# Moving six steps within the hand-written order of VectorE and ScalarE in a three-part decoder block

## The chip, the cores and the metric

The kernel runs on one core of a Trainium2 chip. A core has five engines that run side by side, each with its own queue of instructions in program order: TensorE (PE in the profile; its weight loads are PEld), VectorE (DVE), ScalarE (ACT), GpSimd (POOL) and SyncE (SP), which issues the transfers. They meet through semaphores alone. The metric is the time of one execution on the device, in microseconds.

## The reference, cut to what matters

A batch of 16 sequences of 256 tokens with 128 features goes through self-attention, cross-attention and a linear feed-forward pair, each followed by a residual sum and a layer norm.

```python
def _L0_attn_ref(x, gamma, w_q, w_kv, null_kv, q_scale, k_scale, w_out):   # 16 heads of 64
    xn = (x - mu) * jax.lax.rsqrt(var + LN_EPS) * gamma
    q, k, v = xn @ w_q, xn @ w_kv ...           # k, v preceded by 2 null keys and values
    q = _l2norm(q) * q_scale
    k = _l2norm(k) * k_scale
    sim = jnp.einsum('bhid,bhjd->bhij', q, k) * ATTN_SCALE
    sim = sim + dist[None, None] * slopes[None, :, None, None]
    sim = jnp.where(causal_mask[None, None], neg, sim)
    attn = jax.nn.softmax(sim, axis=-1)
    out = jnp.einsum('bhij,bhjd->bhid', attn, v)
    return out.transpose(0, 2, 1, 3).reshape(b, n, HEADS * DIM_HEAD) @ w_out
...
x = _layernorm(x + _L0_attn_ref(x, ...), axis=-1)
x = _layernorm(x + _L0_xattn_ref(x, ctx_1024, ...), axis=-1)   # 16 heads of 8, 64 keys
x = _layernorm(x + _L0_ffn_ref(x, W1, b1, W2, b2), axis=-1)    # 8 weight groups, no activation
```

## The kernel before

One loop over the 16 sequences, with an order written out by hand for each engine in a function `iteration(i, w, g)`. A sequence is two tiles of 128 tokens (t = 0 and 1). Iteration i holds work on five sequences at once, so that each engine finds something to do: the scores, probabilities and outputs of self-attention for i; values, turned queries and keys, and the second half of their norms for i + 1; layer norm and projection for i + 2 (the layer norm's last step already for i + 3); cross-attention for i - 1; feed-forward for i - 2. The flags a, c, d, e, f, p say whether there is such a sequence (a and p: i + 1, f: i + 2, d: i + 3, c: i - 1, e: i - 2). w is true in odd iterations, in which PE also merges the two feed-forward weights of the next group.

The steps that the change and the prediction touch:

- **Scores of tile 1.** PE writes them in 8 chunks of two heads (L555). DVE adds the position bias and takes the row minimum head by head (`mask_scores`, L1030), ACT takes the exponential (`exponentials`, L1350). After chunk 7 DVE makes the null shift (L1036), ACT `null_exponentials` (L1355), DVE `denominators` (L1043 to L1047: sum, reciprocal rden, null probabilities). Then POOL multiplies the probabilities by rden (`norm_probs`, L1578, 4 instructions for tile 0, 8 for tile 1), PE turns them into psT (`turn_probs`, chunks 0 to 11, L577), DVE or ACT copies them to SBUF (`copy_pT`: DVE chunks 0, 2, 6, 8, 10, ACT the others), PE weighs the values (`weigh_values`, L600), ACT copies the result (`copy_aoT`, L1336) and PE joins the heads (`join_heads`, L610).
- **Norms of queries and keys.** ACT squares the projected rows (L1316), DVE sums them (`sum_squares`, L986, and `floor_squares`, L992), ACT gives a first value (`qk_seed`), and DVE's `norms` makes one Newton step: three instructions, L879, L881 and L883, of 32 columns, the last one into rn. POOL's `norm_qk` (L1569) multiplies the 1024 query and 1024 key columns by it, in two instructions. PE turns the result (`turn_qk`, L537), DVE copies queries (`copy_qT`, L1020), ACT keys.
- `null_scores` (L1002, L1006, L1008) makes the two null keys' scores out of rn of both tiles. `ln1_end` is the Newton step of the first layer norm and its two products (L879 to L892, on ln_small and xn).
- `cross_denominators` (L1095, L1097): the sum xden and its reciprocal xrden, for which POOL's `norm_cross` (L1585) waits.
- `copy_x2T` (L1405, written into the buffer x1T): ACT's copy of the turned x2, for which PE's `feed_forward` (L704) waits.
- `copy_qk` (L1308): ACT's copies of the 8 projected chunks of i + 2 from the two psJ banks.

POOL's own order in an iteration: x1 and x2 plus bias, norm_probs(i, 0), norm_qk(i + 1, 0), spread_values (vexp, L1604), norm_probs(i, 1), spread_keys (kexp, L1594), norm_cross(i - 1), norm_qk(i + 1, 1). Each writes and reads SBUF.

```python
            def norms(n, t):
                dve.wait_ge(qkseed_ready, NT * n + t + 1)
                need(dve, qk_normed, 2 * NT * (n - 1) + 2 * (t + 1) if n else 0)
                newton(seedq[:, t, :], ssq[:, t, :], newt[:, t, :], rn[:, t, :], 0.5 * SEED_SCALE).then_inc(rn_ready, 1)
```

Of the kernel before, what the change touches and what calls it, by code (L numbers as in the profile page):

```python
# [113 lines left out]
def program(nc, x, ctxT, gamma, w_q, w_kv, wqT, wvT, wout, nk, nvT, q_scale, k_scale,  # L114
            xwq, xwk, xwv, xbq, xbk, xbv, xwoT, xbo, w1b, w2T, b2, ident_in, dist_in, nullbias_in,
            hmask_in, hmask2_in, out):
    with ExitStack() as ctx:  # L117
# [737 lines left out]
        def _(dve):  # L855
# [117 lines left out]
            def ln1_end(n):  # L973
                ln_end("ln1", xin1 if n == 1 else xin, xn, (0, 1), n + 1).then_inc(xn_ready, 1)
# [19 lines left out]
# [4 lines that stand above are left out]
# [43 lines left out]
            def denominators(b, t):  # L1041
                dve.wait_ge(pn_ready, NT * b + t + 1)
                steps.mark(dve.tensor_reduce(den[:, t, :], dparts[:, t], AX.X, ALU.add))  # L1043
                steps.wait(dve)
                dve.reciprocal(rden[:, t, :], den[:, t, :]).then_inc(rden_ready, 1)  # L1045
                dve.wait_ge(rden_ready, NT * b + t + 1)
                dve.tensor_tensor(pnn[:, t, :].rearrange("p (h n) -> p h n", n=NULLS), dparts[:, t, :, 1:1 + NULLS],  # L1047
                                  rden[:, t, :].unsqueeze(2).broadcast_to([P, H, NULLS]),
                                  ALU.mult).then_inc(pnn_ready, 1)
# [117 lines left out]
            def iteration(i, w, g):  # L1167
                d, f, a, c, e, p = stages(i)
                if e:
                    add_y2(i - 2)  # L1170
                    ln3_begin(i - 2)
                need(dve, probsT_ready, PC * (i - 1) + TILE_PC[0])
                mask_scores(i, 0, (0, 1))
                if e:
                    ln3_end(i - 2)
                mask_scores(i, 0, (2, 3))
                null_shift(i, 0)
                if p:
                    sum_squares(i + 1, 1, 0)
                need(dve, probsT_ready, PC * i)  # L1180
                for k in range(8):
                    mask_scores(i, 1, (k,))
                    if k == 1:
                        if p:
                            sum_squares(i + 1, 1, 1)
                            floor_squares(1)
                        denominators(i, 0)
                    if k == 3:
                        if e:
                            add_h2(i - 2)  # L1190
                        copy_pT(i, 0)
                    if k == 5:
                        copy_pT(i, 2)
                null_shift(i, 1)
                if e:
                    ln4_end(i - 2)
                denominators(i, 1)
                if c:
                    cross_shift(i - 1, 0)
                    cross_shift(i - 1, 1)  # L1200
                if f:
                    split_xnT(i + 2)
                if d:
                    ln1_begin(i + 3)
                if c:
                    cross_shift(i - 1, 2)
                add_y(i, 0)
                if c:
                    cross_shift(i - 1, 3)
                copy_pT(i, 6)  # L1210
                if p:
                    norms(i + 1, 1)
                if c:
                    cross_denominators(i - 1, 0)
                if a:
                    copy_qT(i + 1, 0)
                copy_pT(i, 8)
                if c:
                    cross_denominators(i - 1, 1)
                if a:  # L1220
                    copy_qT(i + 1, 1)
                if f:
                    sum_squares(i + 2, 0, 0)
                copy_pT(i, 10)
                if f:
                    sum_squares(i + 2, 0, 1)
                    floor_squares(0)
                if a:
                    null_scores(i + 1)
                if d:  # L1230
                    ln1_end(i + 3)
                add_y(i, 1)
                ln2_begin(i)
                if a:
                    copy_qT(i + 1, 2)
                ln2_end(i)
                if f:
                    norms(i + 2, 0)
                if a:
                    copy_qT(i + 1, 3)  # L1240
# [23 lines left out]
        def _(act):  # L1264
# [88 lines left out]
            def null_exponentials(b, t):  # L1353
                act.wait_ge(nulld_ready, NT * b + t + 1)
                act.activation(dparts[:, t, :, 1:1 + NULLS], nulld[:, t, :].rearrange("p (h n) -> p h n", n=NULLS),  # L1355
                               ACT.Exp).then_inc(pn_ready, 1)
# [92 lines left out]
            def iteration(i, w, g):  # L1449
                d, f, a, c, e, p = stages(i)  # L1450
                if e:
                    ln_seed("ln3", (0, 1), i - 1)
                if c:
                    copy_x1T(i - 1)
                if a:
                    copy_v(i + 1, 0)
                exponentials(i, 0, (0, 1))
                if a:
                    copy_v(i + 1, 1)
                if c:  # L1460
                    copy_xqT(i - 1)
                exponentials(i, 0, (2,))
                if e:
                    copy_x2T(i - 2)
                exponentials(i, 0, (3,))
                null_exponentials(i, 0)
                exponentials(i, 1, (0, 1, 2))
                if a:
                    copy_v(i + 1, 2)
                exponentials(i, 1, (3,))  # L1470
                if a:
                    copy_v(i + 1, 3)
                if p:
                    qk_seed(i + 1, 1)
                copy_pnT(i, 0)
                copy_pT(i, 1)
                if e:
                    ln_seed("ln4", (0, 1), i - 1)
                exponentials(i, 1, (4, 5))
                copy_aoT(i, 0, 0)  # L1480
                copy_pT(i, 3)
                exponentials(i, 1, (6, 7))
                null_exponentials(i, 1)
                copy_aoT(i, 0, 1)
                if i == 0:
                    context_kv()
                if c:
                    cross_exponentials(i - 1, 0)
                copy_pT(i, 4)
                if d:  # L1490
                    ln_seed("ln1", (0, 1), i + 4)
                copy_pnT(i, 1)
                copy_pT(i, 5)
                if f:
                    copy_qk(i + 2, 0)
                if c:
                    cross_exponentials(i - 1, 1)
                if f:
                    copy_qk(i + 2, 1)
                if w:  # L1500
                    copy_w12raw(g)
                copy_pT(i, 7)
                if a:
                    copy_kT(i + 1, 0)
                if f:
                    copy_qk(i + 2, 2)
                    square_qk(i + 2, 0, 0)
                copy_aoT(i, 1, 0)
                copy_pT(i, 9)
                if a:  # L1510
                    copy_kT(i + 1, 1)
                if w:
                    copy_w12(g)
                if f:
                    copy_qk(i + 2, 3)
                    square_qk(i + 2, 0, 1)
                copy_pT(i, 11)
                if f:
                    copy_qk(i + 2, 4)
                copy_aoT(i, 1, 1)  # L1520
                if c:
                    copy_xpT(i - 1, 0)
                    copy_xpT(i - 1, 1)
                ln_seed("ln2", (0, 1), i + 1)
                if f:
                    copy_qk(i + 2, 5)
                if a:
                    copy_kT(i + 1, 2)
                if f:
                    qk_seed(i + 2, 0)  # L1530
                if c:
                    copy_xpT(i - 1, 2)
                    copy_xpT(i - 1, 3)
                if a:
                    copy_kT(i + 1, 3)
                if f:
                    copy_qk(i + 2, 6)
                if c:
                    copy_xoT(i - 1)
                if f:  # L1540
                    copy_qk(i + 2, 7)
                    square_qk(i + 2, 1, 0)
                    square_qk(i + 2, 1, 1)
                    copy_nullraw(i + 2)
# [179 lines left out]
```

## Time and profile before

| | |
|---|---|
| time, median of 3 runs | 921.39 us (918.92 to 922.4) |
| the profiled execution: its time | 922.4 us |
| the profiled execution: its span | 920.6 us |
| PE busy | 804.6 us (87%) |
| DVE busy | 716.6 us (78%) |
| ACT busy | 663.2 us (72%) |
| POOL busy | 424.2 us (46%) |
| one iteration in the steady part | 53.1 us (i = 7) |
| granted TensorE clock, mean | 0.961 of full speed |

The span runs from the first to the last instruction; the rest of the execution's time lies around it. The shares are means over the whole program. TensorE is the busiest engine, but 87% says nothing of which stretch it limits, so the prediction reads one iteration in the middle. All times there count from the span's start.

### The profile page before, as it was taken

To read this page: it belongs to the slowest core of one execution; us is meant where nothing else is said; L and a number is where in the kernel's file an instruction comes from. 1 tells how busy PE (TensorE), PEld (TensorE's weight loads), DVE (VectorE), ACT (ScalarE), POOL (GpSimd) and SP (SyncE) were. 2 spreads that over 40 slices of the span, in tenths; PEclk is the share of its full clock that TensorE was granted. 3 is DMA by queue.
4 is the path that set the end of the run, shared out by engine and by line. 5 is a ranking of instruction groups with operands and counts; after the bars stand their busy time and mean duration, and the time that the engine had idled before them with its cause. 6 is when DMAs were issued, how large, how long until landed. Compare 5 with 4: busy or idle time off the path is not lost. (4 is left out here: it accounts for less than half of the span.)

```text
span 920.6 us, 19543 instructions
## 1 busy us (share of the span) xinstructions
PE 804.6 (87%) x6469; PEld 582.9 (63%) x6469; DVE 716.6 (78%) x2504; ACT 663.2 (72%) x1994; POOL 424.2 (46%) x356
## 2 busy tenths in 40 slices
PE   5879989898998989898998989898998989888953
PEld 3657657575666757576675757566675757566622
DVE  6574686988879797888969797888969787887644
ACT  4386777959687786968777786968778695857521
POOL 0317063463717365472727356371836447273511
PEclk9599999999999999999999999999999999999965
DMA  6000001000100001000100001000100000000000
GB/s 204 11 6 2 12 2 36 7 2 11 31 12 7 13 7 36 1 6 14 30 13 7 13 7 31 6 7 13 27 16 7 7 7 25 7 7 7 7 1 12
DMA packets 26418, 15.62 MB, mean 17 GB/s; under 512 B 4304, under 2 KB 25552, under 8 KB 26320
## 3 DMA queue, kind: packets, MB, share of 16 engines
q1 hardware_dynamic: 26320, 14.38, 5.5%
q8 instruction: 53, 0.87, 0.4%
q14 instruction: 45, 0.37, 0.1%
HBM read 12.27 MB, written 2.10 MB: 16 GB/s over the span
## 5 line engine op out<-in xcount | busy, mean ns | idle before, releaser
L1578 POOL TENSOR_TENSOR pr<-pr,rden 128x512 f32<-128x512 f32 x192 | 192.9, 1039 | 170.3 <-DVE rden L1045 170.3
L1350 ACT ACTIVATE pr<-pr,nmin 128x256 f32<-128x256 f32 (+1 forms) x512 | 225.4, 447 | 0.0
L1030 DVE CUSTOM_DVE_ANT_0 pr<-psS,alibi,nullmin 128x256 f32<-128x256 f32 (+1 forms) x512 | 180.3, 413 | 16.9 <-PE psS L555 16.8
L577 PE MATMUL psT<-ident,pr 128*128 128x128 f32 x768 | 123.4, 287 | 18.5 <-POOL pr L1578 18.5
L555 PE MATMUL psS<-kT,qT 64*128 64x256 f32 (+1 forms) x1024 | 111.2, 345 | 32.1 <-DVE nmin L1030 30.4
L1569 POOL TENSOR_TENSOR qk<-qk,rn 128x1024 f32<-128x1024 f32 x64 | 121.0, 1910 | 32.7 <-DVE rn L883 32.7
L577 PEld LDWEIGHTS psT<-ident,pr 128*128 128x128 f32 x768 | 81.5, 142 | 54.9 <-POOL pr L1578 26.7
L555 PEld LDWEIGHTS psS<-kT,qT 64*128 64x128 f32 x1024 | 78.6, 188 | 58.6 <-issue 56.6
L1308 ACT ACTIVATE qk<-psJ 128x512 f32<-128x512 f32 x128 | 75.4, 591 | 47.4 <-PE psJ L445 47.1
L1350 ACT ACTIVATION_READ_ACCUMULATOR pr<-pr,nmin 128x1 f32 x512 | 99.0, 193 | 0.0
L986 DVE TENSOR_REDUCE ssq<-sq 128x16 f32<-128x1024 f32 x64 | 77.6, 1213 | 26.3 <-ACT sq L1316 26.3
L1611 POOL TENSOR_TENSOR x1b<-x,bo 128x256 f32<-128x256 f32 x16 | 11.7, 732 | 167.0 <-DVE r L1102 154.3
L1380 ACT ACTIVATE xp<-xp 128x1024 f32<-128x1024 f32 x32 | 33.9, 1059 | 74.4 <-DVE xp L1090 74.4
L600 PE MATMUL psY<-pT,val 128*64 128x128 f32 x1024 | 78.6, 284 | 2.9 <-ACT aoT L1336 2.5
L1585 POOL TENSOR_TENSOR xp<-xp,xrden 128x1024 f32<-128x1024 f32 x32 | 60.9, 1904 | 43.8 <-DVE xrden L1097 43.7
L537 PE MATMUL psS<-ident,qk 128*128 128x128 f32 x512 | 70.1, 276 | 3.4 <-DVE qT L1020 2.5
L600 PEld LDWEIGHTS psY<-pT,val 128*64 128x64 f32 x1024 | 53.9, 136 | 29.6 <-issue 19.3
L1367 ACT ACTIVATE pT<-psT 128x512 f32<-128x512 f32 x112 | 65.5, 584 | 6.5 <-PE psT L577 6.5
L443 PE MATMUL psJ<-wqk_hi,xnT_hi 128*128 128x512 f32 x128 | 63.8, 499 | 5.3 <-DVE xnT_lo L980 3.0
L1316 ACT ACTIVATE sq<-qk 128x1024 f32<-128x1024 f32 x64 | 65.8, 1052 | 0.4
L537 PEld LDWEIGHTS psS<-ident,qk 128*128 128x128 f32 x512 | 56.7, 140 | 9.6 <-DVE qT L1020 3.6
L1270 ACT ACTIVATE ln_small<-ln_small 128x2 f32<-128x2 f32 x64 | 12.7, 199 | 69.3 <-DVE ln_small L875 69.3
(147 smaller groups left out, 1691.9 us busy)
## 6 DMA issues: line engine op xcount, KB each, us to landing
w1s<-w1b SPq DMA_DIRECT2D x8, 258.0 KB, 2.9
xres<-x SPq DMA_DIRECT2D x16, 128.0 KB, 2.1
w2s<-w2T SPq DMA_DIRECT2D x8, 256.0 KB, 3.2
out<-x SPq DMA_DIRECT2D x16, 128.0 KB, 1.8
xin<-x SPq DMA_DIRECT2D x15, 128.0 KB, 2.3
pr<-w_kv SPq DMA_DIRECT2D x2, 512.0 KB, 5.1
pr<-w_q SPq DMA_DIRECT2D x1, 512.0 KB, 3.6
wo<-wout SPq DMA_DIRECT2D x1, 512.0 KB, 7.7
```

The costliest lines, as they stand in the source:

```text
L537: mm = pe.transpose(psS[isk][:, P * j:P * (j + 1)], qk[n % 2][t][:, col:col + P], ident[:])
L555: mm = pe.matmul(psS[score_bank(t, c)][:, keys * j:keys * (j + 1)], qT[r, h // 2, P * t:P * (t + 1)], kT[r, h // 2, 0:keys], start=True, s ...
L577: mm = pe.transpose(psT[c % 2][:, P * j:P * (j + 1)], pr[t][:, h, P * kt:P * (kt + 1)], ident[:])
L600: mm = pe.matmul(bank[r, P * pair:P * (pair + 1)], val[b % 2][:, kt, DH * h:DH * (h + 1)], pT[c % 4][:, P * j:P * (j + 1)], start=(kt == 0 ...
L986: steps.mark(dve.tensor_reduce(ssq[:, t, H * half:H * (half + 1)], sq[:, HD * half:HD * (half + 1)].rearrange("p (h d) -> p h d", d=DH), A ...
L1030: dve.tensor_tensor_reduce(pr[t][:, h, :], psS[score_bank(t, c)][:, keys * j:keys * (j + 1)], alibi[:, h, SEQ - keys:SEQ], 1.0, nullmin[:, ...
L1308: act.activation(qk[n % 2][t][:, 512 * j:512 * (j + 1)], psJ[c % 2][:], ACT.Copy).then_inc(qk_copied_act, 1)
L1316: act.activation(sq[:, col], qk[n % 2][t][:, col], ACT.Square).then_inc(qk_squared, 1)
L1350: act.activation(pr[t][:, h, :], pr[t][:, h, :], ACT.Exp, bias=nmin[:, t, h:h + 1], scale=-1.0, accum_out=dparts[:, t, h, 0:1]).then_inc(e ...
L1367: act.activation(pT[c % 4][:], psT[c % 2][:], ACT.Copy).then_inc(pT_copied_act, 1)
L1569: pool.tensor_tensor(v, v, rn[:, t, H * k:H * (k + 1)].unsqueeze(2).broadcast_to([P, H, DH]), ALU.mult).then_inc(qk_normed, 1)
L1578: pool.tensor_tensor(pr[t][:, hs, :], pr[t][:, hs, :], rden[:, t, hs].unsqueeze(2).broadcast_to([P, heads, P * (t + 1)]), ALU.mult).then_i ...
```

## The change

Six steps change their place; nothing is added or taken away, and PE, POOL and SP keep their order.

On DVE, `norms(i + 1, 1)` goes from behind `copy_pT(i, 6)` to between the masks of chunk 4 and chunk 5 of tile 1; `ln1_end(i + 3)` and `null_scores(i + 1)` go from behind `floor_squares(0)` to the place that norms left, ahead of `cross_denominators(i - 1, 0)`.

On ACT, `copy_x2T(i - 2)` goes behind the last exponentials of tile 0, the null exponentials and the exponentials of chunk 0 of tile 1; and `copy_qk(i + 2, 4)` goes ahead of `copy_pT(i, 11)`.

```diff
@@ DVE, the loop over the masks of tile 1 @@
                         denominators(i, 0)
+                    if k == 4 and p:
+                        norms(i + 1, 1)
                     if k == 3:
@@ DVE, after the cross shifts @@
                 copy_pT(i, 6)
-                if p:
-                    norms(i + 1, 1)
+                if d:
+                    ln1_end(i + 3)
+                if a:
+                    null_scores(i + 1)
                 if c:
                     cross_denominators(i - 1, 0)
...
                     floor_squares(0)
-                if a:
-                    null_scores(i + 1)
-                if d:
-                    ln1_end(i + 3)
                 add_y(i, 1)
@@ ACT @@
-                exponentials(i, 0, (2,))
+                exponentials(i, 0, (2, 3))
+                null_exponentials(i, 0)
+                exponentials(i, 1, (0,))
                 if e:
                     copy_x2T(i - 2)
-                exponentials(i, 0, (3,))
-                null_exponentials(i, 0)
-                exponentials(i, 1, (0, 1, 2))
+                exponentials(i, 1, (1, 2))
@@ ACT @@
+                if f:
+                    copy_qk(i + 2, 4)
                 copy_pT(i, 11)
-                if f:
-                    copy_qk(i + 2, 4)
```

DVE, between chunk 4 (the bank psS2) and chunk 5 (psS0) of tile 1; each mask of a head is two rows:

```order
 L1030 ISA pr1,nmin<-psS2,alibi,nullmin 128x256
 L1030 ISA nmin 128x1
+L879 TENSOR_TENSOR newt<-seedq 128x32
+L881 SCALAR_TENSOR_TENSOR newt<-newt,ssq 128x32
+L883 SCALAR_TENSOR_TENSOR rn<-newt,seedq 128x32
 L1030 ISA pr1,nmin<-psS0,alibi,nullmin 128x256
 L1030 ISA nmin 128x1
```

The Newton step now stands inside the masks, ahead of chunk 5.

DVE, from copy_pT 6 (the first row) on, before:

```order
L1056 COPY pT2<-psT0 128x512
L879 TENSOR_TENSOR newt<-seedq 128x32
L881 SCALAR_TENSOR_TENSOR newt<-newt,ssq 128x32
L883 SCALAR_TENSOR_TENSOR rn<-newt,seedq 128x32
L1095 TENSOR_REDUCE xden<-xp0 128x16
L1097 RECIPROCAL xrden<-xden 128x16
L1020 COPY qT<-psS0 128x4x128
```

And of the change, in the same place:

```order
L1056 COPY pT2<-psT0 128x512
L879 TENSOR_TENSOR ln_small<-ln_small 128x2
L881 SCALAR_TENSOR_TENSOR ln_small<-ln_small 128x2
L883 SCALAR_TENSOR_TENSOR ln_small<-ln_small 128x2
L892 TENSOR_SCALAR xn<-xin,ln1_mv,ln_small 128x128 x2
L1002 TENSOR_TENSOR newt<-nullraw,rn 128x64
L1006 TENSOR_TENSOR nullneg<-newt,nullbias 128x64
L1008 TENSOR_REDUCE nullmin<-nullneg 128x32
L1095 TENSOR_REDUCE xden<-xp0 128x16
L1097 RECIPROCAL xrden<-xden 128x16
L1020 COPY qT<-psS0 128x4x128
```

Eight instructions stand ahead of the cross-attention's denominators and the first query copy, where three stood.

ACT, near the end of the probabilities (pT3 is copy_pT 11, psJ0 the fourth projection; aoT1 the last heads):

```order
 L1316 ACTIVATE sq<-qk1_0 128x1024
-L1367 ACTIVATE pT3<-psT1 128x512
-L1308 ACTIVATE qk1_1<-psJ0 128x512
+L1308 ACTIVATE qk1_1<-psJ0 128x512
+L1367 ACTIVATE pT3<-psT1 128x512
 L1336 ACTIVATE aoT1<-psY 128x512
```

The two copies have changed places.

## Rows read from the trace of the kernel before

**Rows 1.** Busy time by stretches: us, then each engine's busy us (instructions), clock, DMA

```profile
445.02:475.46 30.44, 30.43 (x261) 23.41 (x262) 23.22 (x58) 19.25 (x39) 16.56 (x13) 1.00 0.11 28
422.38:445.02 22.64, 18.25 (x143) 11.99 (x142) 20.36 (x98) 21.86 (x87) 9.91 (x9) 1.00 0.02 7
```

**Rows 2.** POOL's timeline: start, us, line, operation, out<-in, count; merged rows are one stretch

```profile
438.09 3.76 POOL L1569 TENSOR_TENSOR qk<-qk,rn 128x1024 f32<-128x1024 f32 x2
441.81 0.73 POOL L1604 TENSOR_TENSOR vexp<-xwide,vx 128x256 f32<-128x256 f32 x1
```

**Rows 3.** DVE's timeline: first mask of chunk 5; denominators of tile 1 [idle before, releaser]

```profile
438.58 0.48 DVE L1030 CUSTOM_DVE_ANT_0 pr<-psS,alibi,nullmin 128x256 f32<-128x256 f32 x1
...
444.42 0.20 DVE L1043 TENSOR_REDUCE den<-dparts 128x16 f32<-128x48 f32 x1 [0.74 <-ACT dparts L1355]
```

**Rows 4.** DVE's timeline, in several places: small instructions on SBUF operands

```profile
39.36 0.41 DVE L908 SCALAR_TENSOR_TENSOR kscale<-qks 128x1 f32<-128x1 f32 x1
...
453.47 0.67 DVE L879 TENSOR_TENSOR newt<-seedq 128x32 f32<-128x32 f32 x1
...
472.05 0.19 DVE L881 SCALAR_TENSOR_TENSOR newt<-newt,ssq 128x32 f32<-128x32 f32 x1
...
826.96 1.01 DVE L1002 TENSOR_TENSOR newt<-nullraw,rn 128x64 f32<-128x64 f32 x1
828.01 1.82 DVE L1006 TENSOR_TENSOR nullneg<-newt,nullbias 128x64 f32<-128x64 f32 x1
```

**Rows 5.** POOL's timeline in the same three places

```profile
36.01 3.76 POOL L1569 TENSOR_TENSOR qk<-qk,rn 128x1024 f32<-128x1024 f32 x2 [6.63 <-DVE rn L883]
...
453.05 1.04 POOL L1594 TENSOR_TENSOR kexp<-hmask,kTx 128x512 f32<-128x512 f32 x1
...
827.85 3.76 POOL L1569 TENSOR_TENSOR qk<-qk,rn 128x1024 f32<-128x1024 f32 x2
```

**Rows 6.** ACT's timeline: second seed instruction; first exponential of chunk 5

```profile
438.00 0.23 ACT L1272 ACTIVATE seedq<-lnq 128x32 f32<-128x32 f32 x1
...
440.26 0.49 ACT L1350 ACTIVATE pr<-pr,nmin 128x256 f32<-128x256 f32 x1
```

**Rows 7.** PE's timeline: values weighed with pT 2 and 3; heads joined

```profile
441.87 1.15 PE L600 MATMUL psY<-pT,val 128*64 128x128 f32 x16 [0.20 <-ACT aoT L1336]
...
445.02 2.02 PE L610 MATMUL psY<-wo,aoT 128*128 128x128 f32 x16 [0.56 <-ACT aoT L1336]
```

**Rows 8.** ACT's timeline: copy_x2T; first exponential of chunk 1 of tile 1

```profile
430.92 0.37 ACT L1405 ACTIVATE x1T<-psT 128x256 f32<-128x256 f32 x1
...
433.83 0.51 ACT L1350 ACTIVATE pr<-pr,nmin 128x256 f32<-128x256 f32 x1
```

**Rows 9.** PE's timeline: turn_probs 0 and turn_nulls, with what they waited for

```profile
435.19 0.66 PE L577 MATMUL psT<-ident,pr 128*128 128x128 f32 x4 [1.16 <-POOL pr L1578]
...
437.99 0.27 PE L616 MATMUL psJ<-ident,pnn 128*32 128x128 f32 x1 [0.50 <-ACT val L1330]
```

**Rows 10.** ACT's timeline: copy_qk(i + 2, 4)

```profile
464.47 0.60 ACT L1308 ACTIVATE qk<-psJ 128x512 f32<-128x512 f32 x1 [0.59 <-PE psJ L445]
```

**Rows 11.** PE's timeline: values weighed with pT 10 and 11

```profile
464.36 1.09 PE L600 MATMUL psY<-pT,val 128*64 128x128 f32 x16
```

**Rows 12.** DVE's timeline: copy_qT(i + 1, 0), null_scores, add_y; the last row: iteration 8

```profile
455.92 0.63 DVE L1020 COPY qT<-psS 128x512 f32<-128x512 f32 x1
...
464.77 0.22 DVE L1002 TENSOR_TENSOR newt<-nullraw,rn 128x64 f32<-128x64 f32 x1
...
468.51 0.29 DVE L1062 TENSOR_TENSOR r<-psS,xres 128x128 f32<-128x128 f32 x1 [1.78 <-PE psS L620]
...
508.98 0.63 DVE L1020 COPY qT<-psS 128x512 f32<-128x512 f32 x1
```

**Rows 13.** PE's timeline: the second pair of turn_qk, in iterations 7 and 8

```profile
458.24 1.04 PE L537 MATMUL psS<-ident,qk 128*128 128x128 f32 x8
...
510.39 1.04 PE L537 MATMUL psS<-ident,qk 128*128 128x128 f32 x8
```

More of the change, by code:

```diff
@@ L1516, in iteration @@
                     square_qk(i + 2, 0, 1)
-                copy_pT(i, 11)
                 if f:
                     copy_qk(i + 2, 4)
+                copy_pT(i, 11)
                 copy_aoT(i, 1, 1)
```

## The prediction

> **What bounds the kernel now.** I take one iteration in the steady part, i = 7. Its period is 53.1 us, and the table by stretches splits it where TensorE starts to join the heads of tile 0 [rows 1]. In the second stretch (445.02 to 475.46 us) PE is busy 30.43 of 30.44 us. What is late there on another engine costs nothing until PE has to wait for it, and then it costs its whole length. In the first stretch (22.64 us) PE is busy 18.25 only. There ACT (21.86) and DVE (20.36) set the pace: DVE masks the scores, ACT exponentiates each head behind it. So the two halves add up: a delay in the masking chain is not made up later, because PE has no idle time left in which to catch up. This is the first thing to see. The second is where GpSimd (POOL) is busy, since the change moves VectorE instructions onto that time.
>
> **Part 1: norms(i + 1, 1) goes between the masks of chunk 4 and chunk 5.** Three instructions (L879, L881, L883), 0.19 us each where nothing disturbs them (the row at 472.05 in [rows 4]), about 0.56 us for the three. They would start at 438.58, where chunk 5 starts now [rows 3]. Their new wait, for ACT's seeds, is over by then: the seed exponential ends at 438.23 [rows 6]. Behind them stand the masks of chunks 5, 6 and 7, the copy of pT 2 and the null shift.
> Beside them, POOL runs norm_qk(i + 1, 0), two products from 438.09 to 441.85, and then vexp to 442.54 [rows 2]. That place is no accident of this iteration: POOL's start and these DVE instructions both follow from rden of tile 0.
> What happens to such instructions while POOL works is in the trace. The same L879 at 453.47 took 0.67 us and ended at 454.14, with POOL's kexp, which ends at 454.09 [rows 4, 5]. At 826.96 L1002 took 1.01 us, to 827.97, by when POOL had ended one product and begun the first of norm_qk (at 827.85). The next one, L1006 at 828.01, took 1.82 us, to 829.83, where that product ends (827.85 plus half of the 3.76): a whole POOL instruction more, though DVE had just had its turn [rows 4, 5]. L879, L1002 and L1006 are products or sums with two operands in SBUF. Of the form of L881 and L883 (SCALAR_TENSOR_TENSOR) there is one such row: L908 at 39.36, 0.41 us for one column, ending at 39.77, when POOL's product that began at 36.01 plus 1.88 ends (36.01 + 3.76) [rows 4, 5].
> So I let each of the three wait for the POOL instruction in progress: the first until 439.99, the second until 441.85, the third until 442.54. Chunk 5 then starts at 442.54 instead of 438.58, 3.96 us later.
> The Trainium skill says the same of the form on which I have only one row: SBUF — State Buffer, "Who interferes with whom", states that a DVE instruction with two SBUF inputs contends with a GpSimd instruction that reads SBUF, and that whoever issues first keeps the shared pair for its whole instruction. By that rule all three are held and the time is the 976 us below; if only L879 were held, it would be the 944 us of rival 1.
> Who waits: ACT's exponential of chunk 4 ends its turn at 440.26, where that of chunk 5 starts now [rows 6]. It would get its first masked head at 442.54 + 0.5 = 443.05, so ACT comes **2.8 us** late; the other 1.2 us of the delay is the lead that DVE has over ACT here. ACT then copies aoT, and for that PE waits already now, at 441.87 and again at 445.02 [rows 7]. Both move by 2.8 us. The denominators of tile 1 on DVE wait for ACT too (0.74 us idle before 444.42 [rows 3]) and move with it, and so does POOL. All engines enter PE's full half 2.8 us late. Bounds of this term: 0 if POOL holds nothing (0.56 us is hidden by DVE's lead), 3.96 if ACT were right behind DVE. I take 2.8, for i = 0 to 14: **15 x 2.8 = 42 us**. In iteration 0 there is no vexp and no add_h2, and POOL is still in its shorter products; I count it the same.
>
> **Part 2: what the old place gives back, and what ln1_end and null_scores cost in it.** norms leaves the place after copy_pT 6. ln1_end(i + 3) and null_scores(i + 1) take it. The two run now from 464.77 until 468.51 - 1.78 = 466.73, 1.96 us, ahead of an idle time of 1.78 us in which DVE waits for PE [rows 12]; leaving that place gives nothing back. In the new place the first of them meets kexp as norms did, 0.48 us either way. So all that follows there is 1.96 - 0.56 = 1.4 us later: xden and with it norm_cross and norm_qk(i + 1, 1) on POOL, copy_qT(i + 1, 0 and 1), copy_pT 8 and 10. POOL's products have over two us in hand. Against PE: in an odd iteration the qT copy ends at 455.92 + 0.63 + 1.4 = 457.95 and PE needs it at 458.24: hidden. In an even one, where PE has no FFN weights to merge, it ends at 508.98 + 0.63 + 1.4 = 511.01 and PE turns the next keys at 510.39 [rows 12, 13]: **0.6 us**, in 7 iterations (2 to 14): 4 us. Bounds: 0 to 15 x 0.7. floor_squares(0) will now meet norm_qk(i + 1, 1) on POOL and be held for up to 1.9 us; DVE's wait for PE behind it covers that.
>
> **Part 3: ACT, copy_qk(i + 2, 4) before copy_pT 11.** ACT waits for PE's projection until 464.47, and in that wait it now has copy_pT 11 behind it [rows 10]. The copy would follow the qk copy 0.49 us later and take 0.58: it ends at 465.54. PE's two groups of products start at 464.36 together as one row of 1.09 us [rows 11]; the second, on pT 11, starts at about 464.90 and would wait to 465.58. This is in the half in which PE is full: **0.65 us, 14 times: 9 us**. Nothing is won by the earlier qk copy: PE comes back to that bank two projections later. Bounds 0 to 0.7 each.
>
> **Part 4: ACT, copy_x2T(i - 2) behind the null exponentials and chunk 0 of tile 1.** It goes from 430.92 to 433.83 - 0.27 = 433.56, ends at 433.93 [rows 8], and feed_forward on PE waits for it, in front of the last value projection. PE reaches turn_probs(i, 0) at about 435.45 instead of 435.19, where it now idles 1.16 us for POOL's first product; the quarter of a microsecond left over goes into the 0.50 us at 437.99, where PE waits for ACT's value copy [rows 9]. Cost 0; if that cover were gone, 0.25 x 14 = 3.5 us. The null exponentials come 0.27 us sooner and help nobody, since DVE does not wait for them there.
>
> **The sum.** 42 + 4 + 9 = 55 us on the profiled execution's 922.4 (span 920.6 and 1.8 around it): 977.4. That execution is 1.0 above the median 921.4, so the median comes to **976 us**, 6% slower.
>
> **The rivals.**
> 1. Only L879 is held; L881 and L883 slip through at 0.2 each. norms ends at 439.99 + 0.4 = 440.4, ACT gets chunk 5 at 440.9 instead of 440.26, 0.65 us: 15 x 0.65 + 13 = 23, or **944 us**. For it: only one row, of one column, shows that form held. Against it: that row, and L1006, held right behind L1002.
> 2. Nothing is held: a POOL product and these small instructions get by. Then parts 2 and 3 are left, **934 us**, or about 921 if their covers are wider than I read. Against it: the rows at 453.47, 826.96 and 828.01 [rows 4].
> 3. Not slower: the masking chain gains. If the denominators of tile 0 really waited for the null exponentials (0.27 us sooner now), PE's wait of 1.16 us for POOL would shrink by 0.27 in each of 16 iterations, and the earlier rn and xn would take PE's 0.5 us at 437.99: up to 12 us, **910 to 917 us**. It decides only if norms costs ACT nothing, that is if DVE's lead of 1.2 us over ACT holds it all. Against: DVE comes to the denominators without idling, and a held L879 alone uses up that lead.
> 4. Worse than the sum: the first stretch loses 3.2 instead of 2.8, a third of the way to its bound, and the odd iterations take the qT stall too: 15 x 0.4 + 7 x 0.6 = 10 us more, 986.
>
> **How the numbers follow.** My forecast 0.65 (965 to 985), rival 1 0.15, rival 2 0.10 (half of it at no change), rival 3 0.05, rival 4 0.05. The measurement can tell about 0.5%, 4.6 us. Slower: 0.65 + 0.15 + 0.05 + 0.05 = 0.90; same 0.05; faster 0.05. A range from 940 to 986 takes in the forecast, rivals 1 and 4, and leaves out rivals 2 and 3, 0.15.
>
> **What would show it.** In the profile of the changed kernel, the L879 on newt inside the masks lasting 1.4 us, L881 1.8 and L883 0.6 to 0.7, would prove part 1, and ACT idle about 2.8 us before the exponential of chunk 5; all at 0.19 would prove rival 2. PE waiting 0.65 us for pT before the last value products proves part 3; PE waiting for qT in even iterations alone, part 2. It would be wrong if ACT idled much less than 2.8 us there, or if PE in its second half found idle time that I do not see.

## The result, and the profile after

The changed kernel takes **975.66 us** (median of 4 runs, 973.41 to 981.95) against 920.15 for the kernel before (4 runs, 918.54 to 922.4): a ratio of 1.061 with a 95% interval of 1.056 to 1.067. It is 55.5 us slower, where 55 were forecast. The sum came out closer than its parts deserve: one term of it did not occur, and a cost that was in no term took its place.

The page of the changed kernel, its span and busy times:

```profile
span 975.3 us, 19543 instructions
...
PE 819.6 (84%) x6469; PEld 591.8 (61%) x6469; DVE 762.1 (78%) x2504; ACT 665.3 (68%) x1994; POOL 424.1 (43%) x356
```

DVE is busy 45 us longer with the same 2504 instructions. Nothing was added, so instructions became longer. Busy time here is no work: it is an instruction that has started and cannot go on.

DVE's timeline of the changed kernel, iteration 8, where norms now stands (columns as in rows 3):

```profile
519.53 1.45 DVE L879 TENSOR_TENSOR newt<-seedq 128x32 f32<-128x32 f32 x1
521.01 1.83 DVE L881 SCALAR_TENSOR_TENSOR newt<-newt,ssq 128x32 f32<-128x32 f32 x1
522.88 0.65 DVE L883 SCALAR_TENSOR_TENSOR rn<-newt,seedq 128x32 f32<-128x32 f32 x1
523.45 0.47 DVE L1030 CUSTOM_DVE_ANT_0 pr<-psS,alibi,nullmin 128x256 f32<-128x256 f32 x1
```

POOL's timeline beside it:

```profile
519.03 3.76 POOL L1569 TENSOR_TENSOR qk<-qk,rn 128x1024 f32<-128x1024 f32 x2
522.75 0.72 POOL L1604 TENSOR_TENSOR vexp<-xwide,vx 128x256 f32<-128x256 f32 x1
```

Read the ends, not the starts. L879 ends at 520.98, a little after half of 3.76 behind 519.03. L881 ends at 522.84, with the second product. L883 ends at 523.53, with vexp at 523.47. Each of the three is 32 columns wide, takes 0.19 us when alone, and ended with a POOL instruction. The forecast had 1.4, 1.8 and 0.7. From 519.53 to 523.45 there are 3.92 us, where 3.96 were forecast. It is no accident of this iteration: L881 took 1.82 or 1.83 us in all 15, and L883 0.65 in the 14 that have a vexp. In iteration 0, which has none, L883 took 0.19.

ACT behind it, the first exponential of chunk 5, and what PE then waited for; ACT's timeline:

```profile
523.96 0.51 ACT L1350 ACTIVATE pr<-pr,nmin 128x256 f32<-128x256 f32 x1 [2.68 <-DVE nmin L1030]
```

PE's timeline in the same iteration, with the cross scores behind the values:

```profile
514.92 0.71 PE L704 MATMUL psY<-w,x1T 128*128 128x128 f32 x4 [1.29 <-ACT x1T L1405]
...
525.59 1.65 PE L600 MATMUL psY<-pT,val 128*64 128x128 f32 x16 [2.98 <-ACT aoT L1336]
527.16 2.08 PE L645 MATMUL psS<-kexp,xqT 64*128 64x512 f32 x4
```

In [rows 7] the wait for aoT was 0.20 us. Now PE waits 1.29 us for the copy of x2 and 2.98 us for aoT. There is something new in the second column too: 16 products of values take 1.65 us instead of the 1.15 of [rows 7]. The table by stretches of the changed kernel says why (us, busy times of PE, PEld, DVE, ACT, POOL, then the granted clock):

```profile
519.50:523.50 4.00, 3.11 (x30) 1.98 (x26) 3.93 (x6) 1.75 (x7) 3.97 (x3) 1.00 0.00 0
523.50:526.00 2.50, 0.41 (x8) 0.42 (x8) 2.50 (x11) 2.04 (x7) 0.00 (x0) 0.99 0.00 0
526.00:529.40 3.40, 3.40 (x19) 1.50 (x15) 2.51 (x14) 2.58 (x11) 0.64 (x1) 0.50 0.13 39
529.40:533.00 3.60, 3.60 (x31) 3.15 (x30) 3.50 (x7) 0.95 (x1) 3.60 (x5) 1.00 0.02 5
```

Right behind PE's wait its granted clock is 0.50, the lower of its two levels, 1.2 GHz. In the kernel before no stretch of iterations 1 to 14 is at that level. The changed kernel has one or two such stretches in each of them but iteration 13. The mean clock of the profiled run went from 0.961 to 0.945.

The two halves of two iterations, as [rows 1] shows them of before for i = 7; of the changed kernel, i = 7 and then i = 8:

```profile
447.96:472.04 24.08, 17.94 (x125) 11.99 (x124) 22.66 (x96) 20.62 (x86) 9.16 (x8) 0.93 0.01 2
472.04:504.65 32.61, 32.01 (x279) 24.57 (x279) 24.05 (x60) 20.59 (x41) 17.29 (x14) 1.00 0.11 30
...
504.65:529.53 24.88, 18.14 (x126) 11.49 (x125) 23.51 (x97) 20.63 (x86) 9.93 (x9) 0.93 0.02 7
529.53:560.63 31.10, 30.51 (x271) 23.35 (x269) 23.71 (x59) 19.90 (x38) 16.54 (x14) 1.00 0.04 10
```

These cuts go from the first mask of an iteration to where PE joins the heads, and on to the next first mask. An iteration takes 56.69 and 55.98 us. Before, from first mask to first mask, the table has this for i = 7 and 8:

```profile
423.71:476.79 53.08, 48.68 (x404) 35.40 (x402) 43.58 (x154) 41.11 (x127) 26.46 (x22) 1.00 0.07 19
476.79:528.43 51.64, 47.24 (x394) 34.25 (x392) 44.09 (x154) 40.29 (x124) 26.46 (x22) 1.00 0.03 9
```

So the odd iteration lost 3.6 us and the even one 4.3. With the cut at 445.02 [rows 1] and the start at the first mask, 423.71, the first half of the odd one grew from 21.31 to 24.08, by **2.77**, the second by 0.84. The first half of the even one was 21.31 as well (cut at 498.10) and is 24.88 now, 0.8 more than the odd one's. That 0.8 was in no term of the forecast. And the 0.6 that the forecast had for the even second half is not there: it grew from 30.33 to 31.10, as if only the swap with copy_pT 11 had acted.

The same cuts, added up over iterations 0 to 14: the first halves take 370.1 us where they took 324.35, **45.7** more, and the second halves 470.7 where they took 458.5, **12.2** more. That makes 58. The profiled span grew by 54.7 only, because the first mask of all came at 52.74 us instead of 55.78. Nothing shows that a moved step brought these 3 us: in the phase of loading ahead of it the granted clock was 0.87 here and 0.79 in the profile before, and the first mask comes anywhere from 50.3 to 56.6 us in the profiles of this document.

PE's timeline, second half of iteration 8 of the changed kernel: the second pair of turn_qk, and the two last groups of values with what follows them:

```profile
541.78 1.04 PE L537 MATMUL psS<-ident,qk 128*128 128x128 f32 x8
...
547.37 0.66 PE L600 MATMUL psY<-pT,val 128*64 128x128 f32 x8
548.62 0.66 PE L600 MATMUL psY<-pT,val 128*64 128x128 f32 x8 [0.59 <-ACT pT L1367]
549.21 1.09 PE L668 MATMUL psT<-ident,xp 128*128 128x128 f32 x8
```

turn_qk (541.78) has no wait for the query copy. In [rows 11] the two groups of values are one row of 1.09 us; here they span 549.21 - 547.37 = 1.84 us. The wait is named with 0.59, but the break costs 0.75, since the second group no longer runs into the first.

### The profile page after: what moved, and what is told of

It reads as the page before. It is cut to its first block and busy times, and to the rows that moved or that the text cites. A ratio compares the mean times of both kernels' runs of the same rounds, so it can differ in the third digit from the quotient of the medians.

```text
span 975.3 us, 19543 instructions
## 1 busy us (share of the span) xinstructions
PE 819.6 (84%) x6469; PEld 591.8 (61%) x6469; DVE 762.1 (78%) x2504; ACT 665.3 (68%) x1994; POOL 424.1 (43%) x356
## 5 line engine op out<-in xcount | busy, mean ns | idle before, releaser
L600 PE MATMUL psY<-pT,val 128*64 128x128 f32 x1024 | 85.3, 296 | 48.2 <-ACT aoT L1336 38.6
L577 PEld LDWEIGHTS psT<-ident,pr 128*128 128x128 f32 x768 | 84.0, 144 | 37.2 <-issue 26.0
L600 PEld LDWEIGHTS psY<-pT,val 128*64 128x64 f32 x1024 | 56.5, 142 | 78.0 <-ACT aoT L1336 42.5
L537 PEld LDWEIGHTS psS<-ident,qk 128*128 128x128 f32 x512 | 56.6, 140 | 10.0 <-DVE qT L1020 4.2
```

What stands on the lines that cost most here:

```text
L537: mm = pe.transpose(psS[isk][:, P * j:P * (j + 1)], qk[n % 2][t][:, col:col + P], ident[:])
L577: mm = pe.transpose(psT[c % 2][:, P * j:P * (j + 1)], pr[t][:, h, P * kt:P * (kt + 1)], ident[:])
L600: mm = pe.matmul(bank[r, P * pair:P * (pair + 1)], val[b % 2][:, kt, DH * h:DH * (h + 1)], pT[c % 4][:, P * j:P * (j + 1)], start=(kt == 0 ...
```

## The experiments

Each timed run stands against the kernel before on the same chip: 918.59 us for e1 to e4, 919.34 for e5 to e8, 918.12 for e9 to e11. In an experiment that adds lines the line numbers behind them are a little higher (L880 in e5 is L879 elsewhere).

**e1: norms alone.**

```diff
+                    if k == 4 and p:
+                        norms(i + 1, 1)
...
                 copy_pT(i, 6)
-                if p:
-                    norms(i + 1, 1)
```

> The kernel before with one step of the change alone: norms(i + 1, 1) stands between the masks of chunk 4 and chunk 5. Theory (POOL's instructions hold the three DVE instructions, ACT and PE then wait about 2.8 us in each of 15 iterations): 920 + 42 = 962 us, and if the half-clock stretches of the changed kernel follow from this wait, 0.8 us more in seven iterations, 967. Rival (only L879 is held): 930 us. Rival (the wait comes from another of the six steps): 920 us.

970.78 us, ratio 1.056 (1.051 to 1.061), 52 us more. One of six steps brings nearly the whole loss, more than the 42 us of the hold and more than the 967 us that the expectation reached with the clock counted in. PE's longest wait over the whole run of e1 (us in total, times, the longest):

```profile
PE psY L600 <- ACT aoT L1336: 43.3, 16, 3.0
```

**e2: everything but norms**, which goes back behind copy_pT 6 (the edit is to the changed kernel).

```diff
-                    if k == 4 and p:
-                        norms(i + 1, 1)
...
                 copy_pT(i, 6)
+                if p:
+                    norms(i + 1, 1)
                 if d:
                     ln1_end(i + 3)
                 if a:
                     null_scores(i + 1)
```

> The changed kernel with norms(i + 1, 1) back behind copy_pT 6, ahead of ln1_end and null_scores; all else as changed. Theory: no wait at chunk 5 and no half-clock stretches in the steady part; copy_pT 11 costs 0.6 us in 14 iterations (8 us), and the query copy, now 1.96 us later, holds PE by 1.2 us in even and 0.3 us in odd iterations (10 us): 938 us. Rival (the six steps only work together, or norms is not the cause): 950 to 976 us. Rival (the query copy never holds PE, as in the changed kernel's trace): 929 us.

951.66 us, ratio 1.037 (1.033 to 1.040): 33 us, and 14 above the 938 us of the theory. The number alone fell into the rival's range; that norms is not the cause, as this rival had it, is refuted by e1 and e5. PE's timeline, iteration 8 of e2:

```profile
501.25 1.22 PE L704 MATMUL psY<-w,x1T 128*128 128x128 f32 x4 [1.29 <-ACT x1T L1405]
...
526.52 1.09 PE L537 MATMUL psS<-ident,qk 128*128 128x128 f32 x8 [0.99 <-DVE qT L1020]
```

The wait for qT is there in the even iteration, and a wait of 0.59 us for pT as in e3. The second half of i = 8 takes 32.40 us, 2.1 more than before; that of i = 7 takes 32.61, 0.84 more, so the 0.3 us expected of the query copy in odd iterations is not there. The first row is the missing part: feed_forward took 1.22 us instead of the 0.71 of the changed kernel above. The half clock is there behind the wait for x2, in ten iterations, and each of their first halves takes 0.75 to 0.85 us longer than before: 8 us. So part 4 was not free either, and part 1 is not additive to the rest: 52 and 33 make 85, but the changed kernel lost 55.

**e3: the swap with copy_pT 11 alone.**

```diff
+                if f:
+                    copy_qk(i + 2, 4)
                 copy_pT(i, 11)
-                if f:
-                    copy_qk(i + 2, 4)
```

> The kernel before with copy_qk(i + 2, 4) ahead of copy_pT(i, 11) alone. Theory: PE waits 0.59 us for pT 11 in 14 iterations, and the second stretch is full, so the whole of it counts: 920 + 8 = 928 us. Rival (the wait is taken up by ACT or DVE slack before the next iteration): 920 us.

930.76 us, ratio 1.014 (1.010 to 1.019): 12 us (interval 9 to 17), 0.87 in each of 14 iterations, somewhat over the 0.65 forecast; the second half of an odd iteration takes 32.60 us in its trace where it took 31.77 to 31.80, so nothing was taken up. PE's timeline shows the same pattern as in the changed kernel, 523.75 - 521.92 = 1.83 us:

```profile
521.92 0.66 PE L600 MATMUL psY<-pT,val 128*64 128x128 f32 x8
523.16 0.66 PE L600 MATMUL psY<-pT,val 128*64 128x128 f32 x8 [0.59 <-ACT pT L1367]
523.75 1.09 PE L668 MATMUL psT<-ident,xp 128*128 128x128 f32 x8
```

**e4: norms forward too, but where POOL is idle.**

```diff
+                if p:
+                    norms(i + 1, 1)
                 denominators(i, 1)
...
                 copy_pT(i, 6)
-                if p:
-                    norms(i + 1, 1)
```

> The kernel before with norms(i + 1, 1) moved forward too, but behind ln4_end and ahead of the denominators of tile 1, where POOL is idle and DVE waits 0.74 us for ACT. Theory: what costs in the change is POOL beside it, not the earlier place; the three take 0.19 us each, in that idle time: 919 to 922 us. Rival (any work on DVE between the masks and the denominators is on the path): 920 + 15 x 0.6 = 929 us.

920.19 us, ratio 0.999 (0.997 to 1.002). DVE's timeline of e4, and POOL's:

```profile
442.98 0.18 DVE L879 TENSOR_TENSOR newt<-seedq 128x32 f32<-128x32 f32 x1
443.20 0.19 DVE L881 SCALAR_TENSOR_TENSOR newt<-newt,ssq 128x32 f32<-128x32 f32 x1
443.42 0.19 DVE L883 SCALAR_TENSOR_TENSOR rn<-newt,seedq 128x32 f32<-128x32 f32 x1
```

```profile
441.18 0.74 POOL L1604 TENSOR_TENSOR vexp<-xwide,vx 128x256 f32<-128x256 f32 x1
444.41 8.03 POOL L1578 TENSOR_TENSOR pr<-pr,rden 128x512 f32<-128x512 f32 x8 [2.49 <-DVE rden L1045]
```

POOL idles from 441.92 to 444.41, and the three fall into that. Three chunks, some five microseconds, behind the place of the change, the same three instructions cost nothing.

**e5: the changed kernel without POOL's products beside norms.** The queries and keys of tile 0 are not scaled in it.

```diff
+        spare = sb("spare", [P, 8])
...
                 if p:
-                    norm_qk(i + 1, 0)
+                    pool.wait_ge(rn_ready, NT * (i + 1) + 1)
+                    for k in range(2):
+                        pool.memset(spare[:, 4 * k:4 * k + 4], 0.0).then_inc(qk_normed, 1)
```

> The changed kernel, in which POOL's norm_qk(i + 1, 0) is left out (two small memsets signal in its place, so the queries and keys of tile 0 are not scaled); norms stays between chunk 4 and chunk 5. Theory: with nothing on POOL beside them but the memsets and vexp (0.73 us, right after the probabilities), the three take about 0.2 us each, or one of them up to 0.7; ACT waits for nothing at chunk 5, and parts 2 and 3 are left: 929 to 936 us, no half-clock stretches in the steady part. Rival (the place between the masks costs whatever POOL does, for example by the wait for ACT's seeds): 960 us or more.

943.11 us, ratio 1.026 (1.021 to 1.031). DVE's timeline of e5, at the same place between chunk 4 and chunk 5:

```profile
501.58 0.19 DVE L880 TENSOR_TENSOR newt<-seedq 128x32 f32<-128x32 f32 x1
501.81 0.19 DVE L882 SCALAR_TENSOR_TENSOR newt<-newt,ssq 128x32 f32<-128x32 f32 x1
502.03 0.19 DVE L884 SCALAR_TENSOR_TENSOR rn<-newt,seedq 128x32 f32<-128x32 f32 x1
502.15 0.48 DVE L1031 CUSTOM_DVE_ANT_0 pr<-psS,alibi,nullmin 128x256 f32<-128x256 f32 x1
```

This settles part 1. With nothing changed on DVE, the hold is gone as soon as POOL has no product there. The median is still 7 to 14 us over the theory's range. What is left of the loss is 24 us, and that is what e3, e7 and e8 below lose together: 12 for the swap, 7 for the query copy, 4.6 for the clock behind the wait for x2. The low clock is in nine iterations of e5's trace; the expectation had it in none.

**e6: the changed kernel with work for PE in its wait.**

```diff
+                if a:
+                    need(pe, v_copied, V_CHUNKS * (i + 1) + 3)
+                    for k in range(14):
+                        pe.transpose(psJ[0][:, P * (k % 4):P * (k % 4 + 1)], ident[:], ident[:])
                 weigh_values(i, 2)
```

> The changed kernel with 14 transposes of the identity into an unused bank on PE ahead of weigh_values(i, 2), about 2.1 us of work in a wait of 2.3 to 3.0 us; nobody reads them. Theory (PE's long wait is what lowers its granted clock, and the low clock costs 0.8 us in even iterations): the granted clock stays at 1.0 in the steady part, the first stretch of even iterations falls from 24.9 to 24.1 us, and since PE then reaches the second pair of turn_qk 0.8 us sooner, up to 0.6 us of that comes back as a wait for the query copy: 970 to 974 us. Rival (the clock falls for another reason, the extra work only delays PE): 976 to 980 us.

977.26 us, ratio 1.063 (1.059 to 1.067): not faster than the changed kernel, and inside the range of the rival, not of the theory. The trace has to tell the two apart. The halves of iteration 8 of e6, and the first half of iteration 7:

```profile
506.83:530.90 24.07, 18.28 (x140) 12.34 (x138) 23.12 (x96) 20.63 (x86) 9.17 (x8) 1.00 0.00 1
530.90:562.73 31.83, 30.83 (x269) 23.42 (x269) 24.82 (x60) 19.90 (x38) 17.29 (x14) 1.00 0.05 14
...
450.16:474.24 24.08, 19.53 (x139) 13.53 (x138) 22.61 (x96) 20.64 (x86) 9.17 (x8) 0.93 0.01 2
```

The first half fell from 24.88 to 24.07 with the clock at 1.00, as the theory had it. Odd iterations keep a stretch at the low clock (0.93 in the last line), behind the wait for x2, which the expectation did not have; as in the changed kernel, it costs nothing there, since the half is 24.08. The second half grew from 31.10 to 31.83, and PE's timeline of e6 names what came:

```profile
543.80 1.09 PE L537 MATMUL psS<-ident,qk 128*128 128x128 f32 x8 [0.41 <-DVE qT L1024]
```

This is the term of part 2 that the changed kernel did not show. There PE arrives 0.8 us later, because of its clock, and the query copy is ready by then. One delay hid the other: the 0.8 us that the clock gave back in the first half came back in the second as 0.7. My expectation named the mechanism but let too little of it come back. What taking away the query copy's delay instead would give was not run.

**e7: ln1_end and null_scores alone**, on top of e4.

```diff
                 copy_pT(i, 6)
+                if d:
+                    ln1_end(i + 3)
+                if a:
+                    null_scores(i + 1)
...
-                if a:
-                    null_scores(i + 1)
-                if d:
-                    ln1_end(i + 3)
```

> The kernel of e4 (norms ahead of the denominators of tile 1) with ln1_end and null_scores moved behind copy_pT 6 as in the change. Theory (part 2 of the prediction): the query copy comes 1.4 us later than in the kernel before (the 0.48 us that the first instruction waits for POOL's kexp stays), holds PE 0.6 us in even iterations alone: 920 + 4 = 924 us. Rival (hidden in all iterations): 920 us.

926.28 us, ratio 1.007 (1.003 to 1.011): 7 us, with an interval that holds the 4 of the theory. PE's timeline, iteration 8 of e7:

```profile
507.46 1.09 PE L537 MATMUL psS<-ident,qk 128*128 128x128 f32 x8 [0.42 <-DVE qT L1020]
```

The second half of that iteration takes 31.02 us where it took 30.33; that of iteration 7 takes 31.77, as before. So the query copy costs 0.7 us in even iterations and nothing in odd ones, which is part 2 as it was forecast.

**e8: copy_x2T alone.**

```diff
-                exponentials(i, 0, (2,))
+                exponentials(i, 0, (2, 3))
+                null_exponentials(i, 0)
+                exponentials(i, 1, (0,))
                 if e:
                     copy_x2T(i - 2)
-                exponentials(i, 0, (3,))
-                null_exponentials(i, 0)
-                exponentials(i, 1, (0, 1, 2))
+                exponentials(i, 1, (1, 2))
```

> The kernel before with ACT's copy_x2T behind the null exponentials and chunk 0 of tile 1 alone. Theory (part 4): PE waits up to 1.3 us for it, in time that it spent waiting for POOL; 920 us. Rival (0.25 us is left over in 14 iterations, and PE's waits add up): 923.5 us.

923.98 us, ratio 1.006 (1.003 to 1.010). Slower by some 4.6 us, near the rival's figure, but not by its way. PE's timeline of e8, a row of iteration 7 and two of iteration 8, and the stretch behind the last:

```profile
436.82 0.71 PE L704 MATMUL psY<-w,x1T 128*128 128x128 f32 x4 [1.31 <-ACT x1T L1405]
...
489.94 0.82 PE L704 MATMUL psY<-w,x1T 128*128 128x128 f32 x4 [1.31 <-ACT x1T L1405]
490.41 0.78 PE L443 MATMUL psJ<-wv_hi,xnT_hi 128*128 128x512 f32 x1
```

```profile
490.40:493.80 3.40, 3.40 (x14) 2.54 (x14) 3.23 (x15) 3.40 (x13) 3.40 (x4) 0.50 0.00 0
```

And the first halves of iterations 7 and 8:

```profile
426.53:447.86 21.33, 16.76 (x125) 10.82 (x124) 19.46 (x93) 20.57 (x86) 9.18 (x8) 1.00 0.03 8
479.66:501.89 22.23, 18.18 (x125) 11.93 (x124) 19.61 (x93) 20.56 (x86) 9.17 (x8) 0.92 0.02 7
```

The wait is 1.31 us, as expected, in both. In iteration 7 no fall of the clock follows it, and the half takes 21.33 us, as before: the wait by itself is covered, as part 4 said. In iteration 8 the clock is 0.50 behind it while PE has its last projection, the first probabilities and a pair of scores to do, and the half takes 0.9 us more. The trace has six such iterations.

**e9: e1 with the filler of e6.** The edit is that of e1 with the five lines of e6.

> The kernel of e1 (norms between the masks alone) with the 14 transposes of e6 on PE ahead of weigh_values(i, 2), nobody reads them. Theory (the hold costs 2.77 us in each of 15 iterations; what e1 lost beyond that, about 9 us, is the half-clock stretches behind PE's wait of 3 us): no half-clock stretches in the steady part, first stretch 24.1 us in every iteration, 920 + 42 = 962 us. Rival (the clock falls whatever fills the wait, or its fall is hidden): 970 us or more.

955.84 us, ratio 1.041 (1.037 to 1.044), 6 us under the 962 of the theory. 15 us faster than e1 though PE does 14 more products in each iteration. Iteration 8 of e1, then of e9, by the same cuts:

```profile
499.16:524.49 25.33, 18.71 (x125) 12.01 (x124) 23.63 (x97) 20.62 (x86) 10.38 (x10) 0.90 0.02 6
524.49:555.55 31.06, 31.06 (x270) 24.13 (x269) 22.98 (x59) 20.03 (x38) 16.09 (x13) 0.97 0.04 10
```

```profile
492.08:516.17 24.09, 18.42 (x140) 12.34 (x138) 23.13 (x96) 20.65 (x86) 9.18 (x8) 1.00 0.00 1
516.17:546.53 30.36, 30.36 (x269) 23.44 (x269) 23.15 (x59) 19.80 (x38) 17.30 (x14) 1.00 0.05 15
```

This parts the two costs of e1: the hold by POOL is 955.84 - 918.12 = 38 us (interval 34 to 41), and the rest of e1's 52 us, some 14, is the clock behind it. In e1's own trace iterations 6 and 12 escape the low clock, and their first halves take 24.07 us, like those of e9.

**e10: e8 with 6 transposes in the wait for x2.**

```diff
                 if e:
+                    if a:
+                        need(pe, v_copied, V_CHUNKS * (i + 1) + 2)
+                        for k in range(6):
+                            pe.transpose(psJ[1][:, P * (k % 4):P * (k % 4 + 1)], ident[:], ident[:])
                     feed_forward(i - 2, (i - 2) // 2)
```

> The kernel of e8 (copy_x2T moved alone) with 6 transposes of the identity, about 0.9 us, on PE in its wait of 1.3 us ahead of feed_forward. Theory (the move is free but for the half-clock stretch that its wait brings in every second iteration): no such stretch in the steady part, first stretch 21.3 us in all, 920 us. Rival (the move costs by its order on ACT, whatever the clock does): 924 us.

920.23 us, ratio 1.001 (0.999 to 1.004): the time of the kernel before. PE's timeline of e10 shows the filler, a wait of 0.48 left, and the projection behind it at full clock again:

```profile
479.78 0.88 PE L758 MATMUL psJ<-ident 128*128 128x128 f32 x6
481.13 0.71 PE L704 MATMUL psY<-w,x1T 128*128 128x128 f32 x4 [0.48 <-ACT x1T L1409]
481.60 0.48 PE L443 MATMUL psJ<-wv_hi,xnT_hi 128*128 128x512 f32 x1
```

Its first halves take 21.30 us in iteration 7 and 21.29 in iteration 8, as in the kernel before. The intervals of e8 and e10 still overlap a little (1.003 to 1.010 and 0.999 to 1.004), so it is the halves more than the medians that show it: the order on ACT is free, as part 4 said, and the clock is its whole cost.

**e11: an attempt to do better than both**, an edit to the kernel before. ACT sets the pace of the first half and idles behind aoT.

```diff
-                if p:
-                    qk_seed(i + 1, 1)
...
                 copy_aoT(i, 0, 1)
+                if p:
+                    qk_seed(i + 1, 1)
```

> The kernel before with ACT's qk_seed(i + 1, 1) moved from the middle of the exponentials to behind the last copy of aoT of tile 0, where ACT waits 2.95 us; norms stays behind copy_pT 6. Theory (in the first stretch ACT sets the pace, and PE waits 0.56 us for its copy of aoT at the end): ACT is 0.56 us sooner with that copy in 15 iterations, PE's wait there goes, 920 - 8 = 912 us. Rival (PE or DVE takes the place of ACT at once): 920 us.

921.18 us, ratio 1.003 (1.000 to 1.005). Nothing is won. ACT's idle time behind aoT is 2.57 us where it was 2.95, since 0.56 us of seed work was moved into it. But where the seeds stood, ACT's timeline now has an idle time:

```profile
438.14 0.27 ACT L1360 ACTIVATE pnT<-psJ 32x128 f32<-32x128 f32 x1 [0.45 <-PE psJ L616]
```

ACT waits for PE's transposes of the null probabilities, which themselves wait for ACT's value copy [rows 9]: PE takes ACT's place at once. No run here beats the kernel before.

## Why the prediction was right, and where it was not

**The bound.** That the two halves add up held: the hold's 2.77 us in the first half of an odd iteration come out in full at its end, and the second half kept all that e3's swap cost it.

**Part 1, the hold, was right in mechanism and size.** The three durations, ACT's idle time (2.68 us beside 2.8) and the 2.77 us of an odd iteration are in the trace. e5 shows that POOL's products are the cause and e4 that the earlier place as such is not. The sum of it is 38 us in e9, where 15 x 2.8 = 42 stood. Part of the difference is iteration 0, which the forecast counted like the others: without a vexp its first half grew from 25.46 (e4) to 27.61 (e9), by 2.2. The Trainium skill states (SBUF — State Buffer, "Who interferes with whom") that a DVE instruction with two SBUF inputs contends with a GpSimd instruction that reads SBUF. The trace agrees with it, with L881 at 1.83 us beside a product and at 0.19 in e5. Rival 1, in which only L879 is held, is refuted by that row.

**Part 2, the query copy, was right for the kernel that I reckoned with and wrong for the one that ran.** The step that failed is the wait of 0.6 us at the second pair of turn_qk in even iterations: the changed kernel has none there. e7 (0.42 us), e6 (0.41) and e2 (0.99) have it. The condition that I left out is that PE might come there later for a reason of its own, here the 0.8 us of its low clock.

**Part 3, the swap, was too small.** 0.65 us in 14 iterations, 9 us, was the forecast; e3 measured 12 us, and the second halves of the changed kernel lost 12.2. The wait is 0.59 us, near the forecast, but two groups of products that overlapped now run one behind the other, and both together take 0.75 us longer. The forecast's bound of 0.7 was too low as well.

**Part 4 failed.** "Cost 0" holds for the order alone (e10, and the odd iterations of e8). With the wait of 1.3 us in it, PE's clock falls behind it in some iterations and costs 4.6 us (e8). In the changed kernel it falls there too, in the odd iterations (0.93 in the first half of i = 7), but costs nothing: the wait for aoT behind it is 2.30 us there instead of 2.98, so the hold covers it.

**What was missing altogether** is the clock. I treated a wait of PE as a wait and no more. e1 and e9 put its price behind the longest one at some 14 us, as much as parts 2 and 3 together were thought to cost. In the changed kernel it costs about 0.8 us in an even iteration, 5 us in all. The count of the two profiled executions is then: 45.7 us in the first halves, of which 5 are the clock and about 40 the hold; 12 in the second halves for the swap; and 3 given back before the first mask; together 55. That it equals the forecast's 42 + 4 + 9 is luck in good part: the hold was put a little too high and the swap 3 too low, the 4 of the query copy did not occur while the clock's 5 did, and the 3 at the start are, as far as the runs show, chance.

**Left open.** Why the low clock follows a wait in one iteration and not in the next, where the wait is the same (1.31 us in i = 7 and i = 8 of e8), and comes irregularly in e1, was not tried; so the wait is not the whole condition. That it is part of it rests on three fillers, e6, e9 and e10, behind which the clock was at 1.00. In e10 the filler had also shortened the wait to 0.48 us.

## What to carry to other kernels

Before a small VectorE instruction whose operands lie in SBUF is moved, look at what GpSimd does at its new place. Where GpSimd runs one instruction behind another, price the first at the rest of the GpSimd instruction in progress, and each next one at a whole further one, since three instructions of 0.2 us took 3.9 here. Put them where GpSimd idles, even if that is later in the order. And when a change makes TensorE wait longer in a kernel that is otherwise full, allow for a lower clock behind the wait (here 0.8 or 0.9 us where it came and nothing where it did not); a few useless products in the wait tell in one run whether it is being paid. Read the result by stretches and not only by the total: in e6 the total did not move, because another delay took the place of the first.

## What the runs showed of the hardware that I had not expected

- A wait of 1.31 us on a TensorE that also waited 0.78 and 1.04 us a little earlier was followed by a stretch at 0.50 of the clock in six iterations of e8, and not in the others. Six transposes in that wait, which left 0.48 us of it, kept the clock at 1.00 (e10), and fourteen did so in a wait of 3 us (e9).
- More work made a kernel faster: e9 does 14 products more than e1 in each of 15 iterations and takes 15 us less.
- A break between two groups of matmuls of 0.66 us costs more than the wait that the profile names: 1.84 us for both with a wait of 0.59, against 1.09 as one row.
- A VectorE instruction that is held counts as busy: DVE's busy time rose by 45 us with the same 2504 instructions.
